# Padded low weights, and row numbers prepared ahead, in a fused look-up and interaction kernel

## The chip, the cores and the metric

The kernel runs on one core of a Trainium2 chip. The core has five engines that run their own instruction streams and meet at semaphores: TensorE (PE), VectorE (DVE), ScalarE (ACT), GpSimd (POOL) and SyncE (SP), which here issues nearly all transfers. The metric is the device time of one execution in microseconds; lower is better.

## What is computed

1024 samples have 39 ids each. Each id selects a row of 16 numbers in its own table. Three layers of pairwise products follow, then a small dense tower.

```python
e = jnp.stack([tbl_f[ids[:, f]] for f in range(39)], axis=1)     # 1024 x 39 x 16
x0 = xk = e
for idx, (W, b) in enumerate(params):                            # three layers of 128 outputs
    z = jnp.einsum('bhd,bkd,hks->bsd', x0, xk, W) + b[None, :, None]
    z = jax.nn.relu(z)
    if idx != n_layers - 1:
        xk = z[:, :64, :]
        direct.append(z[:, 64:, :])
    else:
        direct.append(z)
logit = jnp.sum(jnp.concatenate(direct, axis=1), axis=-1)        # 1024 x 256
h = jnp.concatenate([logit, dense_ctx], axis=1)                  # 1024 x 272
h = jnp.maximum(h @ W_top1 + b_top1, 0.0)
h = jnp.maximum(h @ W_top2 + b_top2, 0.0)
y = h @ W_top3
```

## The kernel before

**Tiles and units.** 32 samples times 16 numbers give a tile of 512 columns; there are 32 tiles. The products of a layer are formed as chunks of 128 rows by 512 columns, and up to four chunks make a unit. A unit's name says its layer and its place: 0a, 0b for layer 0, 1a to 1e and 2a to 2e for layers 1 and 2, and 1s, 2s for the last, half chunk of layers 1 and 2.

**Exact and split products.** A NATIVE unit goes to PE as it is, in float32; each of its matmuls shows as two steps in the trace (L703). The others are split in a high and a low part, and take three faster matmuls for each chunk: low part by high weights (L708), high part by low weights (L709), high by high (L710). ACT makes the high parts. The low parts are made by DVE for 0a and 1c (kind OWN) and by POOL for 1b, 1d, 2b, 2d (kind POOL). The half chunks (kind STACKED) keep their high part in partitions 0 to 63 of `stacked` and their low part in partitions 64 to 127, so that one matmul with `ws_hi`, which holds the weights twice, covers both (L692), and a second one with `ws_lo`, on 64 rows, adds high part by low weights (L693).

**The software pipeline.** Turn t of the loop does layer 2 of tile t and layers 0 and 1 of tile t + 1. The lists at L77 to L91 set the order on each engine: FORMED is DVE's order of products, HIGHS is ACT's, OWN_LOWS and POOL_LOWS are the low parts, and TAKEN is PE's order of units. The three lists of each are for the first part (START), for a turn, and for the last part (END). In a turn PE takes 0b 0a 2a 2c 2b 1a 2d 2e 2s 1b 1c 1e 1d 1s. There are 31 turns. When 1s is taken, layer 1 of a tile is complete, and ACT writes the factors of layer 2 from it (`outputs1`), which the next products of DVE need.

**Look-up.** The ids lie in `ids_sb`, 10 a partition for each tile. For each tile POOL adds the tables' offsets (`look_up`, L308) to get row numbers in `rows_sb`, and issues ten indirect gathers (L316). SP waits for them and writes the gathered rows to HBM (`write_x0`, three transfers, L390 to L396), then loads them back in the layouts that the products need: `load_rotations` for layer 0 (`x0_rep`, `x0_rot`), `load_spread` for layers 1 and 2. POOL and SP work in order, so an instruction that waits holds all behind it.

**Fillers.** `keep_busy(n)` (L718) issues n matmuls whose result nobody reads, while PE has nothing else to do in the first part.

**The end.** The dense tower's first layer (`mlp1`, L746) adds the context's share with one matmul on 48 rows (L756) for each of four banks, once for each half of the samples. The first half stands ahead of the last units 2a to 2s.

Of the kernel before, what the change touches and what calls it, by code (L numbers as in the profile page):

```python
# [5 lines left out]
F32 = mybir.dt.float32  # L6
F32R = mybir.dt.float32r
# [5 lines left out]
P = 128  # L13
# [75 lines left out]
TAKEN = (["0b", "0a", "1a", "1b", "1c", "1e", "1d", "1s"],  # L89
# [46 lines left out]
def tower(nc, table, ids, offsets, ctx_t, w0a, w0b, w1, w2, b0, b1, b2, wt1, bt1, wt2, bt2, wt3, out):  # L136
    with ExitStack() as ctx:
# [34 lines left out]
        ws_lo = sb("ws_lo", [HALF, 2, SIZE], F32R)  # L172
# [28 lines left out]
        ctx_parts = sb("ctx_parts", [3 * CTX, BATCH], F32R)  # L201
        wt1c_parts = sb("wt1c_parts", [3 * CTX, H1], F32R)
# [35 lines left out]
        rows_ready = sem("rows_ready")  # L238
        rows_seen = sem("rows_seen")
# [37 lines left out]
        z_lo_ready = sem("z_lo_ready")  # L277
        top_hi_ready = sem("top_hi_ready")
# [16 lines left out]
        def _(pool):  # L295
# [11 lines left out]
            def look_up(tile, half):  # L307
                nc.gpsimd.tensor_tensor(rows_sb[:, half, :], ids_sb[:, bass.ds(tile * SLOTS, SLOTS)], offsets_sb[:],  # L308
                                        ALU.add).then_inc(rows_ready, 1)

            def gather(tile, half, first, end):
                if first == 0:
                    pool.wait_ge(rows_ready, tile + 1)
                    pool.sem_inc(rows_seen, 1)
                for j in range(first, end):
                    nc.gpsimd.indirect_dma_start(  # L316
                        gathered[:, half, DIM * j:DIM * (j + 1)], None, table[:, :],
                        bass.IndirectOffsetOnAxis(ap=rows_sb[:, half, j:j + 1], axis=0),
                    ).then_inc(tile_gathered[half], 16)
# [41 lines left out]
            with pool.Fori(TILES - 3, TILES - 1) as t:  # L361
                for unit in POOL_LOWS[1]:
                    low_parts(t, unit)
            for unit in POOL_LOWS[2]:
                low_parts(END, unit)

        @block.sync
        def _(sp):
# [65 lines left out]

            write_x0(0, 0)
# [17 lines left out]
            def reload(t, half, write=True):  # L453
                reload_rotations(t + 2, half, t)
                for letter in SPREAD:
                    reload_spread(t, letter, half)
                if write:
                    write_x0(t + 3, 1 - half)

            with sp.Fori(0, TILES - 5, 2) as t:  # L460
                reload(t, 0)
                reload(t + 1, 1)
            reload(TILES - 4, 0)
# [10 lines left out]
        def _(dve):  # L474
# [7 lines left out]
            for i, (w, w_hi, w_lo) in enumerate(((w0_sb[:, 0:SPLIT[0], :], w0_hi, w0_lo),  # L482
                                                 (w1_staged, w1_hi, w1_lo), (w2_staged, w2_hi, w2_lo),
                                                 (ws_staged[0:HALF], ws_hi[0:HALF], ws_lo))):
                dve.wait_ge(whi_ready, i + 1)
                nc.vector.tensor_tensor(w_lo[:], w, w_hi[:].bitcast(F32), ALU.subtract).then_inc(wlo_ready, 1)


            dve.wait_ge(wlo_ready, 4)
# [180 lines left out]
        def _(pe):  # L670
# [4 lines left out]
            def contract(t, unit):  # L675
# [38 lines left out]
            pe.wait_ge(wlo_ready, 4)  # L714
# [11 lines left out]
            keep_busy(9)  # L726
# [72 lines left out]
        def _(act):  # L799
# [47 lines left out]
            def factor1(t):  # L847

                act.wait_ge(used[OWN], count(TAKEN, t, "0a", [OWN]))
# [69 lines left out]
            act.wait_ge(top_loaded, 16 * TOP_LOADS)  # L919
            copy(wt1c_hi, wt1c_sb[:]).then_inc(top_hi_ready, 1)  # L920
            copy(ctx_parts[:, :], ctx_sb[:]).then_inc(top_hi_ready, 1)
# [111 lines left out]
```

## Time and profile before

| | |
|---|---|
| median of 3 runs | 1265.18 us (1264.0 to 1266.49) |
| the profiled execution's own time | 1265.24 us |
| its span in the trace | 1263.4 us |
| PE busy | 1223.0 us, 97% |
| DVE busy | 1073.3 us, 85% |
| POOL busy | 964.5 us, 76% |
| ACT busy | 781.2 us, 62% |

PE's busy time counts every matmul from its start to its modelled end, and neighbours overlap, so 97% says that PE is hardly ever without a matmul, not how fast it works. How fast is read from the distance between starts. The other engines' shares are averages over a first part of some 80 us, 31 like turns and a last part; what a stretch costs is read in that stretch.

### The profile page before, as it was taken

What the parts mean: (1) busy time and instruction counts of PE and PEld (TensorE: products, weight loads), DVE (VectorE), ACT (ScalarE), POOL (GpSimd) and SP (SyncE); (2) the same over time, 40 slices, a digit from 0 to 9 for tenths busy, and PEclk for the clock granted to TensorE, in tenths of its full rate; (3) what the DMA queues carried; (4) which work ended last, traced back from release to release, by engine and by line L of the source; (5) the groups of instructions that cost most, each with busy time, mean ns of one, the idle gap of its engine ahead of it and who ended that gap; (6) DMA issues with size and microseconds to landing.
All of it is one profiled execution on the core that took longest, in us unless ns stands there. A gap on an engine that the chain in (4) does not pass through costs nothing.

```text
span 1263.4 us, 14118 instructions
## 1 busy us (share of the span) xinstructions
PE 1223.0 (97%) x3892; PEld 726.9 (58%) x3892; DVE 1073.3 (85%) x694; ACT 781.2 (62%) x866; POOL 964.5 (76%) x484
## 2 busy tenths in 40 slices
PE   3869999999999999999999999999999999999999
PEld 1436565566566556556555556656556656555665
DVE  2749898888989988889898888989888898998872
ACT  2436666666666766666666666666766666676673
POOL 6378988888888888888988888898888888874540
PEclk9979999999999999999999999999999999999999
DMA  7955556665555666555556665555666545465000
GB/s 194 239 136 131 122 123 156 152 141 127 121 132 117 148 152 154 127 124 129 120 131 156 152 139 123 123 127 118 156 152 144 129 119 133 114 145 149 6 0 1
DMA packets 61228, 163.03 MB, mean 129 GB/s; under 512 B 16546, under 2 KB 33986, under 8 KB 48931
## 3 DMA queue, kind: packets, MB, share of 16 engines
q1 hardware_dynamic: 50978, 160.29, 52.6%
q0 software_dynamic: 10240, 2.64, 2.0%
q8 instruction: 3, 0.05, 0.0%
q14 instruction: 7, 0.05, 0.0%
HBM read 158.67 MB, written 4.20 MB: 129 GB/s over the span
## 4 chain that ended last, share of the span: by engine, by line
PE 94%; POOL 3%; issue 2%; DMA 0%; DVE 0%; SPq 0%; POOLq 0%
PE ps L703 48%; PE ps L708 14%; PE ps L709 13%; PE ps L710 13%; POOL gathered L316 3%; PE ps L693 2%; PE ps L692 1%; POOL pool_lo L302 1%; PE ps L753 0%; PE ps L766 0%; PE ps L767 0%; PE ps L755 0%; PE ps L768 0%; PE ps L754 0%; PE ps L776 0%
## 5 line engine op out<-in xcount | busy, mean ns | idle before, releaser
L520 DVE TENSOR_TENSOR prod<-x_spread,ps 128x2048 f32<-128x2048 f32 (+1 forms) x416 | 723.4, 1790 | 135.1 <-ACT ps L801 106.4
L302 POOL TENSOR_TENSOR pool_lo<-prod,pool_hi 128x2048 fp32r<-128x2048 f32 x128 | 586.1, 4592 | 177.4 <-ACT pool_hi L804 176.9
L703 PE MATMUL ps<-prod,w_sb 128*128 128x512 f32 x1408 | 635.3, 596 | 3.9 <-DVE prod L520 3.9
L703 PEld LDWEIGHTS ps<-prod,w_sb 128*128 128x128 f32 x1408 | 264.3, 190 | 284.9 <-issue 262.3
L316 POOL DMA_INDIRECT gathered<-table,rows_sb x320 | 322.5, 1008 | 85.4 <-issue 80.3
L801 ACT ACTIVATE ps<-ps,b_sb 32x512 f32<-32x512 f32 (+1 forms) x384 | 248.1, 646 | 168.7 <-PE ps L693 148.1
L804 ACT ACTIVATE pool_hi<-prod 128x2048 fp32r<-128x2048 f32 x128 | 244.8, 1913 | 132.6 <-DVE prod L520 132.6
L708 PE MATMUL ps<-pool_lo,w_hi 128*128 128x512 f32 x512 | 234.1, 457 | 12.5 <-POOL pool_lo L302 12.5
L709 PE MATMUL ps<-pool_hi,w_lo 128*128 128x512 f32 x512 | 201.1, 393 | 0.0
L710 PE MATMUL ps<-pool_hi,w_hi 128*128 128x512 f32 x512 | 200.8, 392 | 0.0
L804 ACT ACTIVATE own_hi<-prod 128x1536 fp32r<-128x1536 f32 x64 | 108.7, 1698 | 81.8 <-DVE prod L520 81.8
L520 DVE TENSOR_TENSOR prod<-x_rot,ps 128x1536 f32<-128x1536 f32 x64 | 129.0, 2016 | 13.9 <-DMA x_rot<-x_rows 12.9
L708 PEld LDWEIGHTS ps<-pool_lo,w_hi 128*128 128x128 f32 x512 | 96.7, 189 | 75.1 <-POOL pool_lo L302 35.9
L528 DVE TENSOR_TENSOR own_lo<-prod,own_hi 128x1536 fp32r<-128x1536 f32 x64 | 131.3, 2051 | 0.0
L709 PEld LDWEIGHTS ps<-pool_hi,w_lo 128*128 128x128 f32 x512 | 96.9, 189 | 31.5 <-issue 15.5
L710 PEld LDWEIGHTS ps<-pool_hi,w_hi 128*128 128x128 f32 x512 | 96.7, 189 | 21.5
L708 PE MATMUL ps<-own_lo,w_hi 128*128 128x512 f32 x224 | 100.1, 447 | 0.0
L710 PE MATMUL ps<-own_hi,w_hi 128*128 128x512 f32 x224 | 87.5, 391 | 0.0
L709 PE MATMUL ps<-own_hi,w_lo 128*128 128x512 f32 x224 | 87.5, 390 | 0.0
L804 ACT ACTIVATE ps<-prod 64x512 fp32r<-64x512 f32 x64 | 38.1, 596 | 53.9 <-DVE prod L520 53.9
L801 ACT ACTIVATE direct<-ps,b_sb 64x512 f32<-64x512 f32 (+1 forms) x96 | 65.8, 685 | 7.3 <-PE ps L693 4.9
L308 POOL TENSOR_TENSOR rows_sb<-ids_sb,offsets_sb 128x10 int32<-128x10 int32 x32 | 56.7, 1771 | 3.3 <-DMA offsets_sb<-offsets 2.8
(57 smaller groups left out, 502.8 us busy)
## 6 DMA issues: line engine op xcount, KB each, us to landing
x_spread<-x_rows SPq DMA_DIRECT2D x256, 256.0 KB, 5.7
x_rot<-x_rows SPq DMA_DIRECT2D x32, 768.0 KB, 7.9
x_rot<-x_rows SPq DMA_DIRECT2D x32, 576.0 KB, 5.0
x_spread<-x_rows SPq DMA_DIRECT2D x128, 128.0 KB, 2.7
x_rot<-x_rows SPq DMA_DIRECT2D x32, 256.0 KB, 8.4
x_rep<-x_rows SPq DMA_DIRECT2D x32, 192.0 KB, 2.9
x_rot<-x_rows SPq DMA_DIRECT2D x32, 192.0 KB, 5.2
gathered<-table,rows_sb POOLq DMA_INDIRECT x320, 6.4
```

The lines of the kernel that those rows point to most:

```text
L302: nc.gpsimd.tensor_tensor(pool_lo[:, i, 0:end - first, :], prod[:, slot(t, unit), 0:end - first, :], pool_hi[:, i, 0:end - first, :].bitca ...
L308: nc.gpsimd.tensor_tensor(rows_sb[:, half, :], ids_sb[:, bass.ds(tile * SLOTS, SLOTS)], offsets_sb[:], ALU.add).then_inc(rows_ready, 1)
L316: nc.gpsimd.indirect_dma_start(gathered[:, half, DIM * j:DIM * (j + 1)], None, table[:, :], bass.IndirectOffsetOnAxis(ap=rows_sb[:, half, ...
L520: last = nc.vector.tensor_tensor(prod[0:rows, slot(t, unit), c - first:c - first + m, :], left(rows, c, m), right(rows, c, m), ALU.mult)
L528: nc.vector.tensor_tensor(own_lo[0:rows, 0:end - first, :], prod[0:rows, slot(t, unit), 0:end - first, :], own_hi[0:rows, 0:end - first, : ...
L693: mm = nc.tensor.matmul(out_ps, ws_lo[:, layer - 1, :], stacked[0:HALF, :], start=False, stop=stop)
L703: mm = nc.tensor.matmul(out_ps, w_native[rows, c - native_first, :], prod[rows, slot(t, unit), c - first, :], start=begin, stop=finish)
L708: nc.tensor.matmul(out_ps, w_hi[rows, c, :], lo, start=begin, stop=False)
L709: nc.tensor.matmul(out_ps, w_lo[rows, c, :], hi, start=False, stop=False)
L710: mm = nc.tensor.matmul(out_ps, w_hi[rows, c, :], hi, start=False, stop=finish)
L801: return nc.scalar.activation(dst, src, ACT.Relu, bias=bias)
L804: return nc.scalar.activation(dst, src, ACT.Copy)
```

## The change

- `ws_lo` gets 128 rows. DVE sets rows 64 to 127 to zero, and the second stacked matmul reads all of `stacked`. `ctx_parts` and `wt1c_parts` also get 128 rows; POOL zeroes them late in the loop, in memory that the rotations have left, and ACT waits for that.
- POOL forms the row numbers of tiles 0 and 1 first, both ahead of the first gather. Between the gathers of tiles 0 and 1 it adds the offsets to the ids of all other tiles, in place. After that it adds none; SP copies the ten numbers of tile t + 2 from `ids_sb` to `rows_sb` with a transfer, when the gathers of tile t have landed, ahead of the three writes of `write_x0`.
- In the first part POOL gathers tile 2 ahead of its low parts of 1b, and takes those of 1d right behind them.
- In the first part PE takes 0a ahead of 0b, with ten fillers in front instead of nine, and DVE takes the low parts of 0a ahead of the products of 0b.

```diff
-TAKEN = (["0b", "0a", "1a", "1b", "1c", "1e", "1d", "1s"],
+TAKEN = (["0a", "0b", "1a", "1b", "1c", "1e", "1d", "1s"],
...
-        ws_lo = sb("ws_lo", [HALF, 2, SIZE], F32R)
+        ws_lo = sb("ws_lo", [P, 2, SIZE], F32R)
...
-        ctx_parts = sb("ctx_parts", [3 * CTX, BATCH], F32R)
-        wt1c_parts = sb("wt1c_parts", [3 * CTX, H1], F32R)
+        ctx_parts = sb("ctx_parts", [P, BATCH], F32R)
+        wt1c_parts = sb("wt1c_parts", [P, H1], F32R)
...
             def gather(tile, half, first, end):
                 if first == 0:
-                    pool.wait_ge(rows_ready, tile + 1)
+                    pool.wait_ge(rows_loaded[half], 8 * (tile - half + 2))
...
             for tile in range(2):
-                look_up(tile, tile)
+                cols = slice(SLOTS * tile, SLOTS * (tile + 1))
+                nc.gpsimd.tensor_tensor(rows_sb[:, tile, :], ids_sb[:, cols], offsets_sb[:], ALU.add
+                                        ).then_inc(rows_loaded[tile], 16)
+            for tile in range(2):
                 gather(tile, tile, 0, SLOTS)
+                if tile == 0:
+                    ids_by_tile = ids_sb[:, 2 * SLOTS:].rearrange("p (t s) -> p t s", s=SLOTS)
+                    nc.gpsimd.tensor_tensor(ids_by_tile, ids_by_tile, offsets_sb[:, :].unsqueeze(1).to_broadcast(
+                        [P, TILES - 2, SLOTS]), ALU.add).then_inc(rows_ready, 1)
             rows_free(2, 0)
-            look_up(2, 0)
+            gather(2, 0, 0, SLOTS)
             low_parts(START, "1b")
-            gather(2, 0, 0, SLOTS)
+            low_parts(START, "1d")
             rows_free(3, 1)
-            look_up(3, 1)
-            low_parts(START, "1d")
             gather(3, 1, 0, EARLY)
...
                 rows_free(t + 4, half)
-                look_up(t + 4, half)
...
+            pool.wait_ge(prod_ready, count(FORMED, TILES - 2, "0b"))
+            nc.gpsimd.memset(wt1c_parts[:, :].bitcast(F32), 0.0).then_inc(top_zeroed, 1)
+            nc.gpsimd.memset(ctx_parts[:, :].bitcast(F32), 0.0).then_inc(top_zeroed, 1)
...
-            def write_x0(tile, half):
+            def write_x0(tile, half, more=True):
                 sp.wait_ge(tile_gathered[half], 8 * SLOTS * (tile - half + 2))
+                if more:
+
+                    sp.dma_start(rows_sb[:, half, :], ids_sb[:, bass.ds((tile + 2) * SLOTS, SLOTS)]
+                                 ).then_inc(rows_loaded[half], 16)
...
+            sp.wait_ge(rows_ready, 1)
             write_x0(0, 0)
...
+            nc.vector.memset(ws_lo[HALF:P].bitcast(F32), 0.0).then_inc(wlo_ready, 1)
...
-                    if unit == "0a" and t is not START:
+                    if unit == "0a" and t is START:
+                        low_parts(t, "0a")
+                    elif unit == "0a":
                         stacked_low_parts(t)
-                low_parts(t, "0a")
+                if t is not START:
+                    low_parts(t, "0a")
...
-                    mm = nc.tensor.matmul(out_ps, ws_lo[:, layer - 1, :], stacked[0:HALF, :], start=False, stop=stop)
+                    mm = nc.tensor.matmul(out_ps, ws_lo[:, layer - 1, :], stacked[:, :], start=False, stop=stop)
...
-            keep_busy(9)
+            keep_busy(10)
...
-                act.wait_ge(used[OWN], count(TAKEN, t, "0a", [OWN]))
+                if t is START:
+                    act.wait_ge(used[NATIVE], count(TAKEN, t, "0b", [NATIVE]))
+                else:
+                    act.wait_ge(used[OWN], count(TAKEN, t, "0a", [OWN]))
...
             act.wait_ge(top_loaded, 16 * TOP_LOADS)
+            act.wait_ge(top_zeroed, 2)
```

On DVE, the first products stood like this before (x_rot is the data of layer 0, x_spread that of layer 1):

```order
L486 TENSOR_TENSOR ws_lo<-prod,ws_hi 64x256
L520 TENSOR_TENSOR prod<-x_rot,ps 128x1536
L520 TENSOR_TENSOR prod<-x_rot,ps 128x2048
L528 TENSOR_TENSOR own_lo<-prod,own_hi 128x1536
L520 TENSOR_TENSOR prod<-x_spread,ps 128x2048 x4
L528 TENSOR_TENSOR own_lo<-prod,own_hi 128x2048
```

and now, on the same engine and in the same place:

```order
L502 TENSOR_TENSOR ws_lo<-prod,ws_hi 64x256
L504 MEMSET ws_lo 64x256
L537 TENSOR_TENSOR prod<-x_rot,ps 128x1536
L545 TENSOR_TENSOR own_lo<-prod,own_hi 128x1536
L537 TENSOR_TENSOR prod<-x_rot,ps 128x2048
L537 TENSOR_TENSOR prod<-x_spread,ps 128x2048 x4
L545 TENSOR_TENSOR own_lo<-prod,own_hi 128x2048
```

The low parts of 0a (own_lo, 1536 columns) moved ahead of the products of 0b (2048 columns).

On POOL, everything ahead of the loop, before:

```order
L308 TENSOR_TENSOR rows_sb<-ids_sb,offsets_sb 128x10
L316 DMA gathered<-table,rows_sb 128x16 x10
L308 TENSOR_TENSOR rows_sb<-ids_sb,offsets_sb 128x10
L316 DMA gathered<-table,rows_sb 128x16 x10
L308 TENSOR_TENSOR rows_sb<-ids_sb,offsets_sb 128x10
L302 TENSOR_TENSOR pool_lo<-prod,pool_hi 128x2048
L316 DMA gathered<-table,rows_sb 128x16 x10
L308 TENSOR_TENSOR rows_sb<-ids_sb,offsets_sb 128x10
L302 TENSOR_TENSOR pool_lo<-prod,pool_hi 128x2048
L316 DMA gathered<-table,rows_sb 128x16 x7
```

and now:

```order
L329 TENSOR_TENSOR rows_sb<-ids_sb,offsets_sb 128x10 x2
L314 DMA gathered<-table,rows_sb 128x16 x10
L335 TENSOR_TENSOR ids_sb<-ids_sb,offsets_sb 128x300
L314 DMA gathered<-table,rows_sb 128x16 x20
L304 TENSOR_TENSOR pool_lo<-prod,pool_hi 128x2048 x2
L314 DMA gathered<-table,rows_sb 128x16 x7
```

The third set of ten gathers moved ahead of the low parts of 1b, and nothing stands between those of 1b and of 1d any more.

## Rows read from the trace of the kernel before

**Rows 1.** Waits of PE over the whole span: total us, times, longest us.

```profile
PE ps L721 <- DMA x_rows<-gathered: 21.6, 1, 21.6
PE ps L708 <- POOL pool_lo L302: 12.5, 2, 11.7
```

**Rows 2.** PE in order of time, mid loop: start us, duration us, instruction.

```profile
617.84 0.49 PE L693 MATMUL ps<-stacked,ws_lo 64*128 64x512 f32 x1
618.26 0.50 PE L708 MATMUL ps<-pool_lo,w_hi 128*128 128x512 f32 x1
618.60 0.40 PE L709 MATMUL ps<-pool_hi,w_lo 128*128 128x512 f32 x1
...
628.92 0.39 PE L710 MATMUL ps<-pool_hi,w_hi 128*128 128x512 f32 x1
629.15 0.39 PE L692 MATMUL ps<-stacked,ws_hi 128*128 128x512 f32 x1
629.47 0.50 PE L693 MATMUL ps<-stacked,ws_lo 64*128 64x512 f32 x1
629.90 3.70 PE L703 MATMUL ps<-prod,w_sb 128*128 128x512 f32 x8
...
654.37 0.49 PE L693 MATMUL ps<-stacked,ws_lo 64*128 64x512 f32 x1
```

**Rows 3.** PE in order of time, in the last part.

```profile
1215.71 0.50 PE L756 MATMUL ps<-ctx_parts,wt1c_parts 48*128 48x512 f32 x1
1216.14 0.50 PE L753 MATMUL ps<-own_lo,own_hi 128*128 128x512 f32 x1
```

**Rows 4.** ACT, POOL and PE in order of time, behind the last stacked matmul.

```profile
630.00 4.00 ACT L801 ACTIVATE ps<-ps,b_sb 64x512 f32<-64x512 f32 x6 [4.23 <-PE ps L693]
637.06 4.55 POOL L302 TENSOR_TENSOR pool_lo<-prod,pool_hi 128x2048 fp32r<-128x2048 f32 x1 [3.62 <-ACT pool_hi L804]
643.99 9.15 POOL L302 TENSOR_TENSOR pool_lo<-prod,pool_hi 128x2048 fp32r<-128x2048 f32 x2
648.62 0.50 PE L708 MATMUL ps<-pool_lo,w_hi 128*128 128x512 f32 x1
```

**Rows 5.** The page's costliest groups: POOL's look-ups.

```profile
L308 POOL TENSOR_TENSOR rows_sb<-ids_sb,offsets_sb 128x10 int32<-128x10 int32 x32 | 56.7, 1771 | 3.3 <-DMA offsets_sb<-offsets 2.8
```

**Rows 6.** All engines in the first part; the last row: busy in a window, clock, DMA.

```profile
19.14 0.35 SPq L390 DMA_DIRECT2D x_rows<-gathered  x1
33.30 2.29 DVE L520 TENSOR_TENSOR prod<-x_rot,ps 128x2048 f32<-128x2048 f32 x1 [3.22 <-DMA x_rot<-x_rows]
35.51 1.75 DVE L528 TENSOR_TENSOR own_lo<-prod,own_hi 128x1536 fp32r<-128x1536 f32 x1
35.65 5.40 PE L703 MATMUL ps<-prod,w_sb 128*128 128x512 f32 x8 [3.61 <-DVE prod L520]
43.17 4.00 ACT L801 ACTIVATE ps<-ps,b_sb 64x512 f32<-64x512 f32 x6 [11.57 <-PE ps L710]
51.04 4.55 POOL L302 TENSOR_TENSOR pool_lo<-prod,pool_hi 128x2048 fp32r<-128x2048 f32 x1 [19.44 <-ACT pool_hi L804]
53.33 4.41 DVE L528 TENSOR_TENSOR own_lo<-prod,own_hi 128x2048 fp32r<-128x2048 f32 x1
71.10 4.50 POOL L302 TENSOR_TENSOR pool_lo<-prod,pool_hi 128x2048 fp32r<-128x2048 f32 x1
75.66 0.80 PE L708 MATMUL ps<-pool_lo,w_hi 128*128 128x512 f32 x1 [11.71 <-POOL pool_lo L302]
81.91 4.00 ACT L801 ACTIVATE ps<-ps,b_sb 64x512 f32<-64x512 f32 x6 [18.65 <-PE ps L693]
...
36.00:40.00 4.00, 4.00 (x7) 1.54 (x6) 1.26 (x1) 0.00 (x0) 0.00 (x0) 0.60 1.02 214
```

**Rows 7.** POOL and PE in the last part.

```profile
1221.85 9.09 POOL L302 TENSOR_TENSOR pool_lo<-prod,pool_hi 128x2048 fp32r<-128x2048 f32 x2 [13.80 <-ACT pool_hi L804]
1231.90 0.39 PE L708 MATMUL ps<-pool_lo,w_hi 128*128 128x512 f32 x1
```

More of the change, by code:

```diff
@@ L238, in tower @@
         rows_ready = sem("rows_ready")
+        rows_loaded = [sem("rows_loaded_" + half) for half in ("even", "odd")]
         rows_seen = sem("rows_seen")
@@ L277, in tower @@
         z_lo_ready = sem("z_lo_ready")
+        top_zeroed = sem("top_zeroed")
         top_hi_ready = sem("top_hi_ready")
@@ L304, in low_parts @@
                                         ).then_inc(pool_lo_ready, 1)
-            def look_up(tile, half):
-                nc.gpsimd.tensor_tensor(rows_sb[:, half, :], ids_sb[:, bass.ds(tile * SLOTS, SLOTS)], offsets_sb[:],
-                                        ALU.add).then_inc(rows_ready, 1)
             def gather(tile, half, first, end):
                 if first == 0:
-                    pool.wait_ge(rows_ready, tile + 1)
+                    pool.wait_ge(rows_loaded[half], 8 * (tile - half + 2))
                     pool.sem_inc(rows_seen, 1)
@@ L360, in _ @@
                 low_parts(t, "1d")
-            with pool.Fori(TILES - 3, TILES - 1) as t:
+            with pool.Fori(TILES - 3, TILES - 2) as t:
                 for unit in POOL_LOWS[1]:
                     low_parts(t, unit)
+            pool.wait_ge(prod_ready, count(FORMED, TILES - 2, "0b"))
+            nc.gpsimd.memset(wt1c_parts[:, :].bitcast(F32), 0.0).then_inc(top_zeroed, 1)
+            nc.gpsimd.memset(ctx_parts[:, :].bitcast(F32), 0.0).then_inc(top_zeroed, 1)
+            for unit in POOL_LOWS[1]:
+                low_parts(TILES - 2, unit)
             for unit in POOL_LOWS[2]:
@@ L451, in _, with reload @@
             write_x0(2, 0)
-            def reload(t, half, write=True):
+            def reload(t, half, write=True, more=True):
                 reload_rotations(t + 2, half, t)
@@ L457, in reload @@
                 if write:
-                    write_x0(t + 3, 1 - half)
-            with sp.Fori(0, TILES - 5, 2) as t:
+                    write_x0(t + 3, 1 - half, more)
+            with sp.Fori(0, TILES - 7, 2) as t:
                 reload(t, 0)
                 reload(t + 1, 1)
-            reload(TILES - 4, 0)
+            reload(TILES - 6, 0)
+            reload(TILES - 5, 1, more=False)
+            reload(TILES - 4, 0, more=False)
             reload(TILES - 3, 1, write=False)
@@ L480, in _ @@
             nc.vector.tensor_tensor(w0_sb[:], w0_sb[:], w0b_staged, ALU.add).then_inc(w0_ready, 1)
-            for i, (w, w_hi, w_lo) in enumerate(((w0_sb[:, 0:SPLIT[0], :], w0_hi, w0_lo),
-                                                 (w1_staged, w1_hi, w1_lo), (w2_staged, w2_hi, w2_lo),
-                                                 (ws_staged[0:HALF], ws_hi[0:HALF], ws_lo))):
+            for i, (w, w_hi, w_lo) in enumerate(((w0_sb[:, 0:SPLIT[0], :], w0_hi[:], w0_lo[:]),
+                                                 (w1_staged, w1_hi[:], w1_lo[:]), (w2_staged, w2_hi[:], w2_lo[:]),
+                                                 (ws_staged[0:HALF], ws_hi[0:HALF], ws_lo[0:HALF]))):
                 dve.wait_ge(whi_ready, i + 1)
-                nc.vector.tensor_tensor(w_lo[:], w, w_hi[:].bitcast(F32), ALU.subtract).then_inc(wlo_ready, 1)
-            dve.wait_ge(wlo_ready, 4)
+                nc.vector.tensor_tensor(w_lo, w, w_hi.bitcast(F32), ALU.subtract).then_inc(wlo_ready, 1)
+            nc.vector.memset(ws_lo[HALF:P].bitcast(F32), 0.0).then_inc(wlo_ready, 1)
+            dve.wait_ge(wlo_ready, 5)
             def products(t, unit, chunk_rows, left, right, half=None):
@@ L713, in _ @@
             pe.wait_ge(w0_ready, 1)
-            pe.wait_ge(wlo_ready, 4)
+            pe.wait_ge(wlo_ready, 5)
             pe.wait_ge(w1_loaded, 32)
@@ L919, in _ @@
             act.wait_ge(top_loaded, 16 * TOP_LOADS)
+            act.wait_ge(top_zeroed, 2)
             copy(wt1c_hi, wt1c_sb[:]).then_inc(top_hi_ready, 1)
-            copy(ctx_parts[:, :], ctx_sb[:]).then_inc(top_hi_ready, 1)
+            copy(ctx_parts[0:3 * CTX, :], ctx_sb[:]).then_inc(top_hi_ready, 1)
             act.wait_ge(top_lo_ready, 1)
```

## The prediction, made before the changed kernel was run

> **What bounds the kernel now.** I read the waits first, then the order of time on TensorE through one turn of the loop, then the same stretch on the other engines, then the start and the end.
>
> The waits say that TensorE (PE) waits twice for long, 21.6 us until the first gathered rows are in HBM and 11.7 us for GpSimd's (POOL's) low parts of unit 1d [rows 1], both ahead of the loop. After that its matmuls stand back to back, and a turn takes 36.53 us (617.84 to 654.37, the same matmul one turn on [rows 2]), so the loop costs what PE's stream costs, as long as no operand is late.
>
> In that stream one matmul is dearer than its neighbours. Full ones start 0.23 us apart (628.92 to 629.15). The one with the stacked low weights, on 64 rows, starts 0.32 after the one ahead (629.15 to 629.47) and the next starts 0.43 after it (629.90); in the other place 0.42 passes behind it (617.84 to 618.26), and the next step is 0.34 instead of 0.23 (618.26 to 618.60) [rows 2]. That is 0.09 + 0.20 + 0.11 = 0.40 us over the full spacing. The matmul with the context parts, on 48 rows, shows the same 0.43 behind it [rows 3].
>
> One operand in a turn is just in time. From the end of the last stacked matmul (629.47 + 0.50 = 629.97) runs a chain: ScalarE (ACT) writes the next factors from 630.00, VectorE (DVE) forms 2a and 2b, ACT rounds 2b, POOL takes its low parts from 637.06, issues two gathers, takes the low parts of 2d from 643.99, and PE starts 2d at 648.62 [rows 4]. POOL ends at 643.99 + half of 9.15 = 648.57, so PE was released by it. The gap in front of 2d is small (about 0.2 us), but it means that this part of a turn, 18.65 us, is set by the chain and no longer by PE alone. The rest, 2d to the last stacked matmul, 36.5 - 18.65 = 17.9 us, is PE's.
>
> **The loop: padded low weights.** ws_lo grows to 128 rows, the lower half zero, and the matmul reads all of `stacked`. Each of the two stacked pairs in a turn then has the shape of its neighbours. If the row count is what costs, 0.40 goes in each. What of it is on the path? For 2s all 0.40: it lies in PE's own part, and what PE takes after it is ready ahead of time (the next operand, POOL's low parts of 1b, at 643.99 + 9.15 = 653.14, while PE turns to it at 654.8; the ones behind come from the same chain). For 1s, which closes PE's part, the 0.09 before it and the 0.11 by which its own time shrinks (0.50 to the 0.39 of a full one): 0.20. The 0.20 behind it is only time in which PE gets to 2d earlier and waits for POOL longer. So 0.59 to 0.60 a turn: 31 turns x 0.59 = **18.3 us**. Bounds: 31 x 0.79 = 24.5 if the chain to 2d gave way too, and nothing if the dear step is no matter of rows.
>
> A rule speaks against this. The Trainium skill, TensorE: Matmul & The Clock Gate, "Why this matters for your kernels", says that a single matmul on 32 rows takes as long as one on 128, and its section on LDWEIGHTS that a weight load of 32 rows costs the same as one of 128. By it padding gives the loop nothing. The rows agree for the load itself, but not for what stands around it. Another page of the Trainium skill, TensorEngine Tiling (Array Packing), "Key Properties", says that changing the tiling mode drains the engine; a drain on the way in and one on the way out would look like these rows.
>
> **The loop: look-ups.** Before, POOL adds offsets for one tile in each turn, a mean of 1.77 us [rows 5]. Now it adds them all in the prologue, and SP copies 10 numbers per partition with one more transfer, ahead of the writes of x0. On POOL the time was no cost: it sits idle 3.62 us ahead of the low parts of 2b, waiting for ACT [rows 4]. So 0. SP's copy for tile t+2 is issued with the x0 write of tile t, a turn, 36.5 us, before POOL's gathers need it; what queues behind it on SP is the x0 write and the rotations' loads, which wait for a product anyway. Bounds 0 to 0.4 us once, and I take 0.
>
> **The prologue.** The times of before [rows 6], and what becomes of each:
> 1. Both look-ups now stand ahead of the first gather (one more small add; I take 0.2, and 1.77, its mean in the loop [rows 5], is the most), and SP's copy stands ahead of the x0 write (its neighbour's issue takes 0.35; with the gap 0.4). Everything behind comes **0.6 later**. The big add of 300 numbers per partition stands behind the first ten gathers; by the low parts' rate, 4.55 us for 2048 [rows 4], it takes 0.7 to 1 us and ends about when those gathers have landed. If it took 2 us, 1 more is lost.
> 2. DVE waits 3.22 us for x_rot before it forms 0b at 33.30, and only then takes the low parts of 0a (1.75). Now the low parts go first, into that wait. It holds them: 3.22 less 1.75 leaves 1.5 for ACT's high parts of 1536 columns, about what DVE takes for this shape. So free, within 0.3. 0b comes at 33.9, done at 36.2.
> 3. PE takes 0a first, at about 34.0, 9 matmuls in 2.1 us, and ends with 0b: 36.2 + 3.7 (what 8 native steps take at the full clock, as in [rows 2], 629.90) = 39.9. Before, PE sat idle for 3.6 us, resumed at 35.65, and eight steps took 5.40; the granted clock of 36 to 40 is 0.60, on the way between the full and the half level. Now the fillers end at 35.65 - 3.61 + 0.6 + 0.9 for the tenth = 33.5, and the idle time is under 1 us, so I expect the full clock. ACT's first factor: 43.17 becomes 39.9, **3.3 earlier**.
> 4. POOL's low parts of 1b: 51.04 becomes 47.8, ended 52.4. Before, ten gathers stood between 1b and 1d (55.59 to 71.10, 15.5 us); now they stand in the 19.44 us in which POOL waited for 1b. DVE's low parts of 1c wait for POOL's end, as before (4.41 us where the loop has 2.28), and end at 54.5. POOL then does 1d: 54.6 to 59.1, against 71.10 to 75.60.
> 5. PE, by 12 matmuls of 0.23 or six native steps of 0.43 a unit: 1b from 52.5, 1c 55.2, 1e 57.9, 1d 60.5 to 63.2 (before from 75.66 at half speed), the stacked pair to 63.7. ACT's next factors start at **63.8 instead of 81.91: 18.1 us**. From there the turns run as before; seven gathers of tile 3 at 1.55 (15.5 / 10) end by 70.0, ahead of 70.9, at which 2b needs POOL (7.1 behind ACT's start, as 630.00 to 637.06).
>
> Bounds: if POOL's 1d goes ahead of DVE's 1c instead, 1c comes at 59.3 and the stacked pair ends 4 later: 14. If the clock falls in 3, 3 less. With no copy in front, 18.7. A late DMA of x_spread may take 1.
>
> **The end.** Three parts. The four context matmuls of the first half lose 0.40 each, 1.6, but behind them PE meets the last chain to 2d: POOL ends at 1221.85 + 9.09 = 1230.94 and PE came at 1231.90 [rows 7]. Only 1.0 is to be had. The last 2s gives 0.4. The four of the second half, 1.6, count in full: ACT's two outputs per bank take 1.3 (0.67 each, by the six in 4.00 us of [rows 4]) of the 1.6 that then separate them. Together **3.0**. Zeroing the two padded tiles on POOL and the small one on DVE lies in idle time: 1536 columns at the low parts' rate are 3.4 us, less than the 3.62 that POOL idles even in a turn with gathers: 0.
>
> **Sum.** The profiled execution took 1265.24, the median is 1265.18, so they are one. 1265.2 - 18.1 - 18.3 - 3.0 = **1225.8**.
>
> **Rivals.**
> A. The dear step is not due to rows (something else of that matmul, or the zero half costs as much): loop and end give nothing, 1265.2 - 18.1 = 1247. Against it: both short matmuls, of 64 and of 48 rows, show the same steps, and nothing else does. 8%.
> B. The prologue gives 14 or less, by the order of DVE and POOL or by the clock: 1230 to 1233 (4 or 7 more). For it: the shared wait is seen once only, and PE would then idle 4 us, as it did before the clock fell. 20%.
> C. The chain to 2d shortens too: 31 x 0.2 = 6 more, 1220. For it only that POOL has less to do; against it the chain's own links, none of which changes. 7%.
> D. Slower than before: SP's copy arrives late and POOL, which works in order, stands at its gathers with the low parts behind it. POOL has 3.62 - 0.6 = 3.0 us to spare a turn; to lose all 39.4 in 29 turns, the wait must be over 3.0 + 39.4 / 29 = 4.4 us every turn. The copy is issued at least 36.5 us ahead, so it would have to take more than 40. 2%.
> The forecast has 63%.
>
> **How the numbers follow.** About 0.2% (2.5 us) is what a measurement of this kernel can tell from no change. The range takes in B, most of C, and 2 us of unsure terms, and leaves out A and D: 1218 to 1234. Faster 0.97, same 0.01, slower 0.02.
>
> **What would show it.** The matmul with ws_lo has shape 128 and starts 0.23 after the one ahead, with 0.23 behind it; a turn takes 35.9 us; PE's stall ahead of 2d grows from 0.2 to about 0.4. POOL has no small add in the loop. PE's wait of 11.7 is gone; ACT's second set of factors starts near 64; the granted clock stays full from 34 on. It is wrong if a turn stays at 36.5 (A), comes near 35.7 (C), or if the loop starts after 66 (B).

## The result, and the profile after

| | before | after |
|---|---|---|
| median, side by side (4 runs each) | 1265.6 us | 1228.8 us (1228.24 to 1229.84) |
| the profiled execution's own time | 1265.24 us | 1229.84 us |
| its span | 1263.4 us | 1228.0 us |
| ACT starts its first set of factors | 43.17 | 43.78 |
| ACT starts its second set | 81.91 | 67.81 |
| ACT starts its last set | 1214.23 | 1181.32 |
| a turn, as the mean of the 31 between | 36.53 us | 35.92 us |

The ratio is 0.971 (95% interval 0.9695 to 0.9728). 1225.8 was forecast, 1218 to 1234 was the range. In the traces the span lost 35.4 us: 81.91 - 67.81 = 14.1 ahead of the loop, (1214.23 - 81.91) - (1181.32 - 67.81) = 18.8 in the 31 turns, and (1263.4 - 1214.23) - (1228.0 - 1181.32) = 49.17 - 46.68 = 2.5 behind them. The forecast was 39.4 less. The medians lie 36.8 apart and not 35.4, as the profiled execution of after is the slowest of its four; the stretches below are those of the traces.

PE in order of time, mid loop, after (start, duration, instruction), which answers to [rows 2]:

```profile
595.27 0.39 PE L713 MATMUL ps<-stacked,ws_lo 128*128 128x512 f32 x1
...
606.28 0.39 PE L712 MATMUL ps<-stacked,ws_hi 128*128 128x512 f32 x1
606.50 0.39 PE L713 MATMUL ps<-stacked,ws_lo 128*128 128x512 f32 x1
606.73 3.59 PE L723 MATMUL ps<-prod,w_sb 128*128 128x512 f32 x8
...
631.23 0.39 PE L713 MATMUL ps<-stacked,ws_lo 128*128 128x512 f32 x1
```

The matmul with ws_lo starts 0.22 behind its neighbour and the next one 0.23 later, where 0.32 and 0.43 stood, and it lasts 0.39 instead of 0.50. From 595.27 to 631.23 is one turn, 35.96 us.

What keeps the turn from giving the full 0.8 is seen on POOL and on PE's weight load, in the same turn (in brackets the idle time ahead and what ended it), which answers to [rows 4]:

```profile
613.99 4.55 POOL L304 TENSOR_TENSOR pool_lo<-prod,pool_hi 128x2048 fp32r<-128x2048 f32 x1 [3.02 <-ACT pool_hi L824]
620.90 9.16 POOL L304 TENSOR_TENSOR pool_lo<-prod,pool_hi 128x2048 fp32r<-128x2048 f32 x2
...
625.56 0.19 PEld L728 LDWEIGHTS ps<-pool_lo,w_hi 128*128 128x128 f32 x1 [0.98 <-POOL pool_lo L304]
```

POOL ends the low parts of 2d at 620.90 + 4.58 = 625.48 and PE starts 2d right behind. From the end of the last stacked matmul (606.50 + 0.39 = 606.89) that is 18.67, where 18.65 was worked out for before: the chain kept its length, and PE now waits for it in every turn. The view of the chain that ended last says so for the whole execution. Its first row, shares of the span by engine, is this on the page of before:

```profile
PE 94%; POOL 3%; issue 2%; DMA 0%; DVE 0%; SPq 0%; POOLq 0%
```

and this on the page of after:

```profile
POOL 59%; issue 25%; PE 12%; DVE 1%; DMA 1%; ACT 1%; POOLq 0%; SPq 0%; DVEq 0%; ACTq 0%
```

A loop that PE bounded has become one in which POOL's low parts and its issues of gathers are on the path. These shares say which of two nearly equal chains ends last, not how much there is to gain: the wait is 0.40 us a turn (e7 below).

The first part after, all engines in order of time, which answers to [rows 6]; the last row is a window with PE's granted clock as the third number from the end:

```profile
17.92 1.13 POOL L335 TENSOR_TENSOR ids_sb<-ids_sb,offsets_sb 128x300 int32<-128x300 int32 x1
19.37 0.53 SPq L400 DMA_DIRECT2D rows_sb<-ids_sb  x1
19.95 0.59 SPq L403 DMA_DIRECT2D x_rows<-gathered  x1
31.22 1.75 DVE L537 TENSOR_TENSOR prod<-x_rot,ps 128x1536 f32<-128x1536 f32 x1 [11.51 <-DMA x_rot<-x_rows]
34.52 1.76 DVE L545 TENSOR_TENSOR own_lo<-prod,own_hi 128x1536 fp32r<-128x1536 f32 x1 [1.55 <-ACT own_hi L824]
36.20 2.28 DVE L537 TENSOR_TENSOR prod<-x_rot,ps 128x2048 f32<-128x2048 f32 x1
36.33 0.50 PE L728 MATMUL ps<-own_lo,w_hi 128*128 128x512 f32 x1 [2.76 <-DVE own_lo L545]
39.40 4.34 PE L723 MATMUL ps<-prod,w_sb 128*128 128x512 f32 x8
43.78 4.00 ACT L821 ACTIVATE ps<-ps,b_sb 64x512 f32<-64x512 f32 x6 [9.29 <-PE ps L723]
51.65 11.18 POOL L304 TENSOR_TENSOR pool_lo<-prod,pool_hi 128x2048 fp32r<-128x2048 f32 x2 [7.07 <-ACT pool_hi L824]
53.94 4.41 DVE L545 TENSOR_TENSOR own_lo<-prod,own_hi 128x2048 fp32r<-128x2048 f32 x1
67.81 4.00 ACT L821 ACTIVATE ps<-ps,b_sb 64x512 f32<-64x512 f32 x6 [3.94 <-PE ps L713]
...
38.00:40.00 2.00, 2.00 (x5) 1.37 (x5) 0.47 (x1) 0.00 (x0) 1.39 (x3) 0.50 1.10 236
```

The order came as planned: low parts of 0a into DVE's wait, 0b ready when PE wants it, 1b and 1d one behind the other on POOL. From the first to the second set of factors are 24.03 us instead of 38.74. But DVE's first product stands at 31.22 instead of 28.32, PE waits 2.76 us in front of 0a, and the clock is at the half level (1.2 of 2.4 GHz) from 38 to 40. The first set of factors is 0.6 later than before, not 3.3 earlier. The waits of PE are gone but for the first (total, times, longest), which answers to [rows 1]:

```profile
PE ps L741 <- DMA x_rows<-gathered: 22.3, 1, 22.3
PE ps L728 <- DVE own_lo L545: 2.8, 1, 2.8
PE ps L728 <- POOL pool_lo L304: 0.8, 1, 0.8
```

### The profile page after: what moved, and what is told of

It is laid out like the page before. It is cut to its first block, busy times and chain, and to the rows that moved or that the text cites. A ratio compares the mean times of both kernels' runs of the same rounds, so it can differ in the third digit from the quotient of the medians.

```text
span 1228.0 us, 14017 instructions
## 1 busy us (share of the span) xinstructions
PE 1195.4 (97%) x3894; PEld 731.6 (60%) x3894; DVE 1074.1 (87%) x695; ACT 781.4 (64%) x866; POOL 916.1 (75%) x457
## 4 chain that ended last, share of the span: by engine, by line
POOL 59%; issue 25%; PE 12%; DVE 1%; DMA 1%; ACT 1%; POOLq 0%; SPq 0%; DVEq 0%; ACTq 0%
POOL pool_lo L304 35%; POOL gathered L314 24%; PE ps L723 5%; PE ps L728 2%; PE ps L730 2%; PE ps L729 2%; DVE prod L537 1%; DMA x_rot<-x_rows 1%; PE ps L786 0%; ACT ps L821 0%; ACT pool_hi L824 0%; PE ps L788 0%; PE ps L787 0%; PE ps L796 0%; DMA gathered<-table,rows_sb 0%
## 5 line engine op out<-in xcount | busy, mean ns | idle before, releaser
L728 PE MATMUL ps<-pool_lo,w_hi 128*128 128x512 f32 x512 | 230.3, 450 | 4.6 <-POOL pool_lo L304 0.8
L728 PEld LDWEIGHTS ps<-own_lo,w_hi 128*128 128x128 f32 x224 | 42.3, 189 | 18.7 <-issue 7.4
```

The costliest lines, as they stand in the source:

```text
L728: nc.tensor.matmul(out_ps, w_hi[rows, c, :], lo, start=begin, stop=False)
```

## The experiments

e1 to e4 share one set of runs of the kernel before (median 1267.76 us), r_after and e5 to e7 another (1266.38), e9 and e10 a third (1267.18). Ratios compare across the sets, times best within one. The times in the expectations are counted from 1265.6, so a ratio times 1265.6 stands beside them.

**e1, the padded low weights alone, on the kernel before.** The context tiles stay at 48 rows.

```diff
-        ws_lo = sb("ws_lo", [HALF, 2, SIZE], F32R)
+        ws_lo = sb("ws_lo", [P, 2, SIZE], F32R)
...
+            nc.vector.memset(ws_lo[HALF:P].bitcast(F32), 0.0).then_inc(wlo_ready, 1)
...
-                    mm = nc.tensor.matmul(out_ps, ws_lo[:, layer - 1, :], stacked[0:HALF, :], start=False, stop=stop)
+                    mm = nc.tensor.matmul(out_ps, ws_lo[:, layer - 1, :], stacked[:, :], start=False, stop=stop)
```

> The kernel before with the padded low weights alone. Theory (a matmul on fewer than 128 rows costs PE 0.40 us around it, and 0.59 of the 0.79 in a turn is on the path): a turn of 35.94 instead of 36.53 us, time 1265.6 - 31 x 0.59 - 0.4 = about 1247. Rival (rows do not matter, the loop gained by the look-ups that left POOL): a turn of 36.5, time 1265. Rival (nothing but PE bounds the turn): 35.74, time 1241.

Measured: 1248.0 us, ratio 0.984 (0.9819 to 0.9857). PE in its loop, and the first row of its chain:

```profile
587.21 0.39 PE L694 MATMUL ps<-stacked,ws_hi 128*128 128x512 f32 x1
587.44 0.39 PE L695 MATMUL ps<-stacked,ws_lo 128*128 128x512 f32 x1
...
623.38 0.39 PE L695 MATMUL ps<-stacked,ws_lo 128*128 128x512 f32 x1
...
POOL 57%; issue 35%; PE 5%; DVE 2%; ACT 0%; POOLq 0%; DMA 0%; SPq 0%; DVEq 0%; ACTq 0%
```

From ACT's second set (84.48) to its last (1198.12) are 31 turns of 35.92, just those of after. So the rows of the one matmul are the whole gain of the loop, the look-ups that left POOL's turn have no share in it, and the chain already goes over POOL. A turn of 35.74, which an unhindered PE would have given, did not come. From the last set to the end are 48.88 us against 49.17, so the last stacked matmul gives 0.3 and the context matmuls give the rest of the end, 48.88 - 46.68 = 2.2. Rival A is out.

**e2, the order of POOL's gathers alone, on the kernel before.**

```diff
             look_up(2, 0)
-            low_parts(START, "1b")
             gather(2, 0, 0, SLOTS)
+            low_parts(START, "1b")
+            low_parts(START, "1d")
             rows_free(3, 1)
             look_up(3, 1)
-            low_parts(START, "1d")
```

> The kernel before with only this moved: in the first part POOL gathers tile 2 ahead of the low parts of 1b, and 1d follows 1b. Theory (the whole gain of the first part is this move): ACT's second set of factors starts at 81.9 - 14.7 = 67.2, time 1251. Rival (the order 0a before 0b holds part of it): 70 or later, time 1254 or more.

Measured: 1252.64 us, ratio 0.988 (0.9866 to 0.9902). ACT in the first part:

```profile
44.02 4.00 ACT L801 ACTIVATE ps<-ps,b_sb 64x512 f32<-64x512 f32 x6 [11.52 <-PE ps L710]
...
68.25 4.00 ACT L801 ACTIVATE ps<-ps,b_sb 64x512 f32<-64x512 f32 x6 [4.13 <-PE ps L693]
```

24.23 us lie between the sets, 14.5 less than before, and a turn stays at 36.53. The second set starts 13.7 earlier than before, since the first came 0.85 later in this execution. This one move of ten gathers is worth about as much as the whole gain ahead of the loop in after (14.1). All else that the change does there comes to nothing when added up; e5 shows that it is made of a gain and a loss.

**r_after, the changed kernel once more.** It was run to learn whether the late first product belongs to the kernel or to one execution.

> The changed kernel once more, to stand beside the others on one chip. If the late first products (31.2) were chance of the one execution, its profile shows 29 to 30; if SP's copy ahead of the write makes them late, 30.5 to 31.5 again. Ratio to the kernel before 0.971.

Measured: 1229.75 us, ratio 0.9705 (0.9689 to 0.972). DVE's first product at 31.26, ACT's sets at 43.76 and 67.77, all within 0.05 of after, and PE's wait in front of 0a is 3.15 us. The late product belongs to the kernel.

The fall of the clock does not belong to it in the same way. Each execution's mean granted clock is on record, and it is 0.999 in the profiled executions whose trace shows a stretch at the half level (after, r_after, e3, e5, e7, e10) and 1.000 where the trace shows none (e4, e6, e9). By this mark the clock stayed full in one of the four executions of after (1228.24 us; the others took 1228.77 to 1229.84) and in two of the five of r_after (1227.54 and 1228.58; the others took 1229.75 to 1230.67).

**e3, the changed kernel without SP's copy.** POOL looks up again in each turn, as before, and the big add is gone.

```diff
-                cols = slice(SLOTS * tile, SLOTS * (tile + 1))
...
+                look_up(tile, tile)
...
                 rows_free(t + 4, half)
+                look_up(t + 4, half)
...
-                if more:
-
-                    sp.dma_start(rows_sb[:, half, :], ids_sb[:, bass.ds((tile + 2) * SLOTS, SLOTS)]
-                                 ).then_inc(rows_loaded[half], 16)
```

> The changed kernel without SP's copy and without the add over all ids: POOL adds the offsets for each tile as before, everything else as in the changed kernel. Theory (the look-ups in the loop are hidden in POOL's idle time): a turn of 35.95 as in the changed kernel. On the first part: if SP's copy only costs its issue, the first products of DVE come 0.7 earlier, at 30.5, time 1228. If the copy also slowed the transfers behind it, they come at 28.3 to 28.6, PE idles under 1 us, the clock stays full, and the time is 1224.

Measured: 1228.45 us, ratio 0.969 (0.9675 to 0.9705). A turn takes 35.93, so the 1.98 us of look-up that POOL now has in every turn of the loop cost nothing there. In the first part:

```profile
19.61 0.35 SPq L400 DMA_DIRECT2D x_rows<-gathered  x1
...
29.61 1.75 DVE L533 TENSOR_TENSOR prod<-x_rot,ps 128x1536 f32<-128x1536 f32 x1 [10.28 <-DMA x_rot<-x_rows]
...
34.72 0.50 PE L724 MATMUL ps<-own_lo,w_hi 128*128 128x512 f32 x1 [2.00 <-DVE own_lo L541]
...
37.84 4.28 PE L719 MATMUL ps<-prod,w_sb 128*128 128x512 f32 x8
...
42.16 4.00 ACT L817 ACTIVATE ps<-ps,b_sb 64x512 f32<-64x512 f32 x6 [9.29 <-PE ps L719]
```

The product comes 1.6 earlier and ACT's set 1.6 earlier than in after. The clock fell all the same, after a wait of 2.00: eight steps take 4.28. The product stands between what was expected of the issue alone (30.5) and of a landing that recovers in full (28.3 to 28.6). The time does not tell e3 from after: the intervals overlap.

**e4, the copy behind the writes of x0.** All else as in after, the big add too.

```diff
-                if more:
-
-                    sp.dma_start(rows_sb[:, half, :], ids_sb[:, bass.ds((tile + 2) * SLOTS, SLOTS)]
-                                 ).then_inc(rows_loaded[half], 16)
                 n = SLOTS * DIM
...
                 sp.dma_start(x0_rows(tile, FULL * n, [[rest, 1], [1, rest]]), gathered[FULL:FULL + 1, half, 0:rest]
                              ).then_inc(x0_written[half], 16)
+                if more:
+
+                    sp.dma_start(rows_sb[:, half, :], ids_sb[:, bass.ds((tile + 2) * SLOTS, SLOTS)]
+                                 ).then_inc(rows_loaded[half], 16)
```

> The changed kernel with SP's copy issued behind the three writes of x0 instead of ahead of them. If the copy costs only its place in SP's order: first products of DVE 0.6 earlier, at 30.6, time 1228. If the small pieces of the copy delay what queues behind them, the loads of layer 0 are still late (31 or later) but the write is early; time 1228 to 1229. If being ahead of the write was the whole of it, products at 28.5, time 1224.

Measured: 1229.84 us (1227.95 to 1229.98), ratio 0.9697 (0.9682 to 0.9712). Its trace:

```profile
30.42 1.75 DVE L537 TENSOR_TENSOR prod<-x_rot,ps 128x1536 f32<-128x1536 f32 x1 [10.33 <-DMA x_rot<-x_rows]
...
35.54 0.50 PE L728 MATMUL ps<-own_lo,w_hi 128*128 128x512 f32 x1 [1.46 <-DVE own_lo L545]
...
37.73 3.70 PE L723 MATMUL ps<-prod,w_sb 128*128 128x512 f32 x8
...
41.47 4.00 ACT L821 ACTIVATE ps<-ps,b_sb 64x512 f32<-64x512 f32 x6 [7.78 <-PE ps L723]
...
38.00:40.00 2.00, 2.00 (x6) 0.80 (x6) 0.00 (x0) 0.00 (x0) 1.70 (x2) 1.00 1.06 212
```

PE waits 1.46 and the clock stays full. From the first product to ACT's first set are 41.47 - 30.42 = 11.05 us, and 12.56 in after: the fallen clock costs 1.5. The set is 2.3 earlier than in after, 0.8 by the product and 1.5 by the clock. But the 1.5 is not a gain of the copy's new place. The profiled execution is the fastest of five. Two of them have a mean clock of 1.000 (1227.95 and 1228.31 us) and three 0.999 (1229.84 to 1229.98), so with the copy in its new place the clock still fell in three of five. The intervals of e4 and after overlap.

**e5, the changed kernel with 0b ahead of 0a in the first part, on PE and DVE, as before.**

```diff
-TAKEN = (["0a", "0b", "1a"
+TAKEN = (["0b", "0a", "1a"
...
-                    if unit == "0a" and t is START:
-                        low_parts(t, "0a")
-                    elif unit == "0a":
+                    if unit == "0a" and t is not START:
                         stacked_low_parts(t)
-                if t is not START:
-                    low_parts(t, "0a")
+                low_parts(t, "0a")
```

> The changed kernel with the first part's old order of 0b and 0a on PE and DVE (fillers stay ten). Theory (the order is worth what the first products to ACT's first factor show, 12.6 against 14.8): ACT's first factor 2.3 later than in the changed kernel, time +2.3. Rival (the order is worth nothing once the clock falls): time +0 to 0.5.

Measured: 1232.67 us, ratio 0.9731 (0.9718 to 0.9745); r_after, on the same chip, 1229.75. The first product is where it was (31.20), PE waits 4.03, and ACT's first set starts at 45.90, 2.1 later. The order of 0a and 0b is worth 2.1 us in the trace and 2.9 in the median; in the median some of it is clock, with a mean of 0.997 in three of the five executions, which r_after never has. The order does earn its place; the late product and the clock hid that.

**e6, thirteen fillers instead of ten.**

```diff
-            keep_busy(10)
+            keep_busy(13)
```

> The changed kernel with 13 fillers instead of 10, which fill PE's 2.8 us of idle time ahead of 0a. Theory (the idle time of 2.8 lets the clock fall, and that costs 9 matmuls 1.0 and 8 steps 0.7): clock full from 34 on, ACT's first factor 1.6 earlier, time -1.6. Rival (nothing but the data sets it): 0.

Measured: 1228.48 us, ratio 0.9699 (0.9686 to 0.9713). PE:

```profile
22.40 14.29 PE L741 MATMUL ps<-w_sb 128*128 128x512 f32 x26 [22.40 <-DMA x_rows<-gathered]
...
38.60 3.59 PE L723 MATMUL ps<-prod,w_sb 128*128 128x512 f32 x8
```

The fillers cover the wait and the clock stays full, as in e4. From the first product to ACT's first set are 11.75 us instead of 12.56; that is 0.7 more than e4, since the fillers run past the moment at which 0a is ready (36.12 is its start, 35.54 the end of its low parts). The net is 0.8 in the trace. ACT's first set stands at 42.23, 1.6 earlier than in after as expected, but half of that is a product that came earlier by itself (30.48). All five executions have a mean clock of 1.000, where after and r_after have it in three of nine. The gain is too small for the ratio.

**e7, no gathers between the low parts of 2b and 2d.** In after POOL issues two of tile t + 3 there, between the two sets of low parts on which the chain to 2d runs. Now all nine stand ahead of 2b.

```diff
-            EARLY, MIDWAY = 7, 9
+            EARLY, MIDWAY = 9, 9
```

> The changed kernel with nine gathers of a tile ahead of the low parts of 2b and none between 2b and 2d (one stays between 1b and 1d). Theory (POOL's chain to 2d sets 18.65 us of each turn, 0.42 more than PE needs): PE's wait ahead of 2d goes, a turn takes 35.53, 29 x 0.42 = 12 less, ratio to the changed kernel 0.990. Rival (POOL has no room for two more gathers ahead of 2b, 3.0 idle against 2.5): a turn of 35.7 to 36, 0 to 7 less. Rival (PE does not wait there): 35.95, no change.

Measured: 1217.65 us (1216.25 to 1218.4), ratio 0.9608 (0.9595 to 0.9621). The first row of its chain, then POOL and PE in a turn:

```profile
PE 95%; DVE 1%; POOL 1%; DMA 1%; issue 1%; ACT 0%; SPq 0%; DVEq 0%; POOLq 0%
...
608.62 4.55 POOL L304 TENSOR_TENSOR pool_lo<-prod,pool_hi 128x2048 fp32r<-128x2048 f32 x1 [0.38 <-ACT pool_hi L824]
...
614.14 4.59 POOL L304 TENSOR_TENSOR pool_lo<-prod,pool_hi 128x2048 fp32r<-128x2048 f32 x1 [0.97 <-ACT pool_hi L824]
...
619.48 0.79 PE L728 MATMUL ps<-pool_lo,w_hi 128*128 128x512 f32 x1
```

POOL ends 2d at 614.14 + 4.59 = 618.73 and PE turns to it at 619.48, without a wait. The idle 3.02 us that POOL had ahead of 2b went to the two gathers (0.38 is left). A turn takes 35.52, the mean of the 31 turns, 0.40 less than in after: 12.3 us in all. The chain over POOL was the bound in after, and the chain view is PE's again, 95%.

**e10, e7 with the low stacked matmul back on 64 rows.**

```diff
-                    mm = nc.tensor.matmul(out_ps, ws_lo[:, layer - 1, :], stacked[:, :], start=False, stop=stop)
+                    mm = nc.tensor.matmul(out_ps, ws_lo[0:HALF, layer - 1, :], stacked[0:HALF, :], start=False, stop=stop)
```

> The run with EARLY, MIDWAY = 9, 9, and the low stacked matmul back on 64 rows in the loop. Theory: with all shapes full the chain to 2d held back 0.20 us of the 0.79 to 0.80 that padding saves in a turn; where the chain has more room, padding is worth all of it, so without it a turn takes 35.52 + 0.79 = 36.31 us, and the time is some 25 us above 1217.65, near 1242. Rival: padding is worth 0.59 whatever the chain does; then a turn takes 36.11 and the time is near 1236.

Measured: 1242.71 us (1242.18 to 1242.79), ratio 0.9805 (0.979 to 0.982). PE mid loop:

```profile
575.42 0.39 PE L712 MATMUL ps<-stacked,ws_hi 128*128 128x512 f32 x1
575.74 0.50 PE L713 MATMUL ps<-stacked,ws_lo 64*128 64x512 f32 x1
576.17 1.12 PE L723 MATMUL ps<-prod,w_sb 128*128 128x512 f32 x2
...
612.07 0.50 PE L713 MATMUL ps<-stacked,ws_lo 64*128 64x512 f32 x1
```

A turn takes 36.33 (575.74 to 612.07), 0.81 more than in e7. Where nothing else is late, padding is worth both of the 0.40; in after it was worth 0.61, and the chain to 2d kept 0.20. The step and its split, 0.59 on the path and 0.20 held back, stand as the prediction had them. The four kernels also give PE's stall ahead of 2d: 36.53 - 36.33 = 0.20 us with short matmuls, 35.92 - 35.52 = 0.40 with padded ones.

**e9, what beats both kernels: e3 with e7's gathers and twelve fillers.**

```diff
-            EARLY, MIDWAY = 7, 9
+            EARLY, MIDWAY = 9, 9
...
-            keep_busy(10)
+            keep_busy(12)
```

> The run with POOL's gathers moved away from between 2b and 2d (EARLY, MIDWAY = 9, 9), and with it the look-ups back in POOL's turn (no copy of SP, no big add) and 12 fillers instead of 10. If the theory holds that the copy in the first part costs 0.6 us of issue and about 1 us of later landing, and that look-ups in the turn cost nothing, a turn stays at 35.52 us and ACT's second factors come at 66 to 67 instead of 68.66: 1.6 to 3 us less than 1217.65, about 1215. Rival: with the chain to 2d no longer the limit, POOL's 1.77 us of look-up in every turn lie on the path and a turn gets longer than 35.6 us; the time then comes out above 1219.

Measured: 1214.89 us (1214.73 to 1215.06), ratio 0.9586 (0.9573 to 0.9599). DVE's first product at 29.10, eight steps of PE in 3.70 at the full clock, ACT's sets at 40.37 and 65.00, a turn of 35.53. POOL has the look-up in its turn again, and still ends in time:

```profile
605.30 4.54 POOL L304 TENSOR_TENSOR pool_lo<-prod,pool_hi 128x2048 fp32r<-128x2048 f32 x1 [0.37 <-ACT pool_hi L820]
```

The clock stayed full in all five executions. So the padding, the order of the gathers and that of 0a and 0b, with e7's gathers and more fillers, beat both kernels without the prepared row numbers and their copy. How much leaving these out gives is not separated from the two fillers more: e9 is 0.0022 of the ratio below e7, the intervals just overlap, and the clock fell in four of e7's five executions.

## Why the prediction came out as it did

**The loop, 18.3 forecast, 18.8 measured: right.** The dear step is a matter of rows (e1), it is 0.40 for each matmul (e10: 0.81 for two), and 0.20 of it is held back by the chain to 2d. The small excess is 0.61 a turn instead of 0.59. PE's stall ahead of 2d did grow, from 0.20 to 0.40, as forecast.

**The rule of the Trainium skill against it.** The rows of e10 and after stand next to it: a weight load is 0.18 to 0.19 us with 64 rows or 128, and what is dear is 0.09 ahead of the short matmul, 0.20 and 0.11 behind it. The Trainium skill, TensorE: Matmul & The Clock Gate, "Why this matters for your kernels", has a single matmul on 32 rows at the time of one on 128. By that e1 would have given nothing; it gave 18.7 us in the loop. The rule of the Trainium skill, TensorEngine Tiling (Array Packing), "Key Properties", that a change of mode drains the engine, fits where the time lies, on both sides of the short matmul; no run here tells a drain from another cost of changing the row count.

**Look-ups in the loop, 0 forecast: right** (e3: 35.93 with them, after: 35.92 without; e9: 35.53 with them, e7: 35.52 without).

**The first part, 18.1 forecast, 14.1 measured: 4.0 short.** From the first set of factors on, the working held: 23.9 forecast between the sets, 24.03 measured, and DVE went between POOL's two low parts as forecast. What failed lies ahead of the first set, forecast at 39.9 and measured at 43.78:
- Step 1, "everything behind comes 0.6 later". The write of x0 is 0.8 later (19.95 against 19.14). That was nearly right, but the data then lands later as well: from this write to DVE's first product are 11.3 us in after, 9.2 in before. The traces with the copy ahead of the write have 11.3, 11.2, 11.0, 10.5, 12.3 and 11.1 (after, r_after, e5, e6, e7, e10), those without any copy 9.2, 10.2, 10.0, 10.0 and 9.5 (before, e1, e2, e3, e9), e4 with it behind 10.7. The mean of the six is 11.2, that of the four beside before 9.9. So 28.9 became 31.22, **2.3 late**: 0.2 of issue and 2.1 of landing. Of these 2.1, about 0.7 is an early landing in the profiled execution of before (9.2 against the 9.9 of its kin), and about 1.3 comes with the prepared row numbers. So the forecast rested on one execution whose start was luckier than most, and the sum had no term for a later landing.
- Step 3, "the idle time is under 1 us, so I expect the full clock". With the product 2.3 late PE idled 2.76, and the clock fell: 9 matmuls and 8 steps took 43.74 - 36.33 = 7.4 us where e4 took 41.43 - 35.54 = 5.9. That is **1.5 more**. The late product used up the margin, but the step had a chance in it as well: e4, whose product came 0.8 earlier in its trace, lost the clock in three of five executions, and after and r_after kept it in three of nine. Only where fillers cover the whole wait was it full each time (e6 and e9, ten executions). No run had the wait of under 1 us that the forecast counted on.
- 2.3 + 1.5 + 0.1 between the sets = 3.9 of the 4.0 in the profiled execution.

Rival B gave the first part 14 or less and 1230 to 1233. The first part came out at its bound, and its sign was there: the loop starts at 67.81, after the 66 that were to tell of B. Of the two ways B named, the clock accounts for 1.5 of the 4.0 and the order of DVE and POOL for nothing; the larger share, the late landing, was in no rival. The time, 1228.8, fell between the forecast and B.

**The end, 3.0 forecast, 2.5 measured.** The last stacked matmul gave 0.3 of 0.4 and the context matmuls 2.2 of 2.6, the split by e1's end (e10's end, 47.07 against 46.69 in e7, gives the stacked one 0.4). PE does meet the chain there: it starts 2d at 1198.11, and POOL ended at 1188.95 + 9.10 = 1198.05.

**The other rivals.** A fell with e1. C fell too: the chain did not shorten, 18.67 against 18.65, and when it was shortened by hand (e7) the turn gave 0.40, twice what C gave it. D did not come: POOL's gathers wait for no copy in the loop.

**What stays open.** Why the landing is 1.3 us later. The write of x0 is not slower: from its issue to the first load that waits for it are 2.25 us in after and 2.37 in before. The time goes between the loads of the rotations and DVE's product. The first of these loads, before and after:

```profile
22.82 0.58 SPq L408 DMA_DIRECT2D x_rot<-x_rows  x1
...
23.52 0.67 SPq L421 DMA_DIRECT2D x_rot<-x_rows  x1
```

From it to the product are 28.32 - 22.82 = 5.50 us before and 31.22 - 23.52 = 7.70 after; 5.5 to 6.5 in the five traces without any copy, 6.9 to 8.4 in the six with the copy ahead of the write, and 6.9 in e4. The gathers of the next tile share this time. From 24.4 to 26.2 their queue holds 30.9% of the DMA engines' time in after, and 14.5% to 44.4% in the six with the copy ahead: least in e6, whose product comes soonest behind the write, and most in e7, whose product comes latest behind it. It holds 8.0% in e4 and at most 0.5% in the five without a copy. That points to gathers colliding with the reads.

e3 took out the copy and the big add at once, but the big add does not hold the gathers back: the first one behind it is issued at 19.20 in after, and at 19.17, 19.34 and 19.28 in before, e1 and e2, where POOL forms the row numbers of tile 1 at this place. That leaves the copy as the likelier cause. It is not shown: no run has one without the other, and why the copy should bring the gathers' data into this stretch is not known.

## What to carry to other kernels

In a stream of full matmuls look for those on fewer rows and price the steps on both sides of them, by the distance between starts; zero rows that make the shapes alike can be free. Before such a saving is counted over all turns, ask at each of its places which operand comes next and how late its chain is: the part that only brings PE earlier to a wait is lost, and the next gain lies in that chain (here two gathers between two low parts, 12 us for two numbers). Work taken off an engine that has idle time gains nothing, as here the look-ups. What replaces it can cost where every microsecond is on the path: the small transfer ahead of the first write delays it by its issue at least. And a start forecast from one trace should allow for what differs between executions, here 1 us in the landing of the first loads and 1.5 to 2 us by whether the clock falls.

## What the runs showed of the hardware that was not expected

- POOL's add of 10 numbers per partition takes 0.21 us where nothing hinders it, and ten times that in the loop: of the 32 in the kernel before the shortest took 207 ns and the middle one 1986 ns, so [rows 5] gives a mean that no single look-up took. The adding is not slower there. All 28 look-ups of the loop begin while DVE takes the low parts of 1c, an operation with both inputs in SBUF, and end 0.06 us behind it (617.38 + 2.29 = 619.67 and 617.73 + 1.99 = 619.72, kernel before):

```profile
617.38 2.29 DVE L528 TENSOR_TENSOR own_lo<-prod,own_hi 128x2048 fp32r<-128x2048 f32 x1
617.73 1.99 POOL L308 TENSOR_TENSOR rows_sb<-ids_sb,offsets_sb 128x10 int32<-128x10 int32 x1
619.69 4.62 POOL L302 TENSOR_TENSOR pool_lo<-prod,pool_hi 128x2048 fp32r<-128x2048 f32 x1
```

  The one of 0.44 us at 17.93 ends 0.06 us behind such an operation too. POOL's next low parts, those of 1d, start 0.03 us behind the end of DVE's with the look-up, and 0.09 us ahead of it without (after, e7). So the look-up filled time in which POOL had nothing to do, and taking it out could give nothing. In the first part the two of after took 0.4 us together and its 300 numbers 1.13.
- The clock was kept in a profiled execution in which PE had waited 1.46 us in front of 0a (e4), and fell after waits of 2.00 (e3), 2.76 (after) and 3.15 (r_after). The executions beside them show that this is no fixed line: it fell in three of e4's five. The half level cost 1.5 us between the traces of e4 and after.
- A copy of 40 bytes in each of 128 partitions takes SP 0.53 us to issue and makes the next transfer's issue 0.59 instead of 0.35.
